# Half-size matmul slots beside a scan, q and k before the norm's sizes, and small VectorE operations that share a slot

### What does this kernel compute?

```python
# first recurrence: four derivatives for each of 128 steps, each needs the one before
def _derivative(q, p, drive, coupling, bias):
    i_couple = jnp.tanh(q) @ coupling.T
    dq = q - q ** 3 / 3.0 - p + drive + i_couple + bias
    dp = EPSILON * (q + ALPHA - BETA * p)
    return (dq, dp)
# x = x + ffn(q of every step); second recurrence, a GRU cell over x
    gi = x @ W_ih + b_ih
    gh = h @ W_hh + b_hh
    ...
    h_new = (1.0 - z) * n + z * h
# last layers: attention with decay over the GRU's outputs, 16 heads of 16
    h = _rmsnorm(x, qkv_norm_w, eps)
    qkv = h @ _weight_quant(qkv_w).T
    scores = jnp.einsum('bhtd,bhsd,hts->bhts', qi, ki, mask)
    intra = jnp.einsum('bhts,bhsd->bhtd', scores, vi)
    ...
    out = _rmsnorm(_rmsnorm(out, norm_w, 1e-06), proj_norm_w, eps) @ _weight_quant(proj_w).T
# then x = x + out, a causal convolution over the steps (16 taps), and a quantized feed-forward of 704
```

### What does the change do?

A unit's scores become two groups of 4 matmuls with a slot each, its values two of 6; v of a sequence takes four slots with one matmul each, not two with two. q and k no longer come after the sizes (row sums of squares) and their factors but ahead of them, and the sizes take two slots with two groups each, not four with one. Some small VectorE operations that follow one another (size_q and size_k, inverse and value_scale, the two of var, two of x_steps, two of h_steps) share a slot. From slot 512 on, where the first recurrence has ended, TensorE's work is placed in the first two slots of each step only. In half 1 the order of the matmuls stays as it was. The hunks in `scores` and `values` put `part` through: each half has two of the four `g`, waits are taken in part 0 and semaphores are raised in part 1.

```diff
@@ -1043,7 +1043,7 @@
 
     def taken(engine, name, slot):
         if engine == "pe":
-            return slot % (4 * TILE) in busy
+            return slot % 4 < 2 if slot >= 4 * S else slot % (4 * TILE) in busy
         return engine == "dve" and slot % (4 * TILE) in (tight_for_wide if name[0] in wide else tight)
 
     def place(engine, names, slot, before):
@@ -1052,7 +1052,8 @@
                 slot += gaps.get((before, engine), 1)
             while taken(engine, name, slot):
                 slot += 1
-            slots[name] = slot
+            for one in name if isinstance(name, list) else [name]:
+                slots[one] = slot
             before = engine
         return slot, before
 
@@ -1063,26 +1064,37 @@
         return at
 
     at = chain((first, None), ("pool", "constants"), ("act", ("squares", 0, 0), ("squares", 0, 1)),
-               ("dve", ("hn", 0, 0), ("hn", 0, 1), ("hn_mid", 0, 0), ("hn_mid", 0, 1), ("squares_mid", 0, 0),
-                ("squares_mid", 0, 1)), ("pe", *(("sizes", n) for n in range(2 * B))),
-               ("dve", "size_q", "size_k", "inverse", "value_scale"))
+               ("dve", ("hn", 0, 0), ("hn", 0, 1), ("hn_mid", 0, 0), ("hn_mid", 0, 1)))
+    split_at, pe_at = chain(at, ("dve", ("squares_mid", 0, 0), ("squares_mid", 0, 1))), at
     for n in range(8):
-        at = chain(at, ("pe", ("qk", n)), ("act", ("qk_hi", n)), ("dve", ("qk_split", n)))
+        if n >= 1 and slots["qk_split", n - 1] > pe_at[0]:
+            pe_at = (slots["qk_split", n - 1], "dve")
+        pe_at = chain(pe_at, ("pe", ("qk", n)))
+        act_at = chain(pe_at, ("act", ("qk_hi", n)))
+        split_at = chain(max(act_at, split_at), ("dve", ("qk_split", n)))
+    for n in range(2):
+        pe_at = chain(max((slots["qk_split", 7], "dve"), pe_at), ("pe", ("sizes", 2 * n)))
+        slots["sizes", 2 * n + 1] = slots["sizes", 2 * n]
+    at = chain(max(pe_at, split_at), ("dve", ["size_q", "size_k"]))
+    pe_at, at = at, chain(at, ("dve", ["inverse", "value_scale"]))
     for b in range(B):
-        at = chain(at, ("pe", ("v", b, 0), ("v", b, 1)), ("act", ("v_hi", b)), ("dve", ("v_split", b)))
+        pe_at = chain(pe_at, ("pe", *(("v", b, c, n) for c in range(2) for n in range(2))))
+        at = pe_at = chain(max(at, pe_at), ("act", ("v_hi", b)), ("dve", ("v_split", b)))
     for u in range(4 * B):
-        at = chain(at, ("pe", ("scores", u)), ("dve", ("decayed", u), ("pr_mid", u)), ("pe", ("values", u)))
-    at = chain(at, ("dve", "on"), ("act", ("ss", 1), ("ss", 0)), ("dve", ("var", 0), ("var", 1)), ("pool", "factor"),
+        at = chain(at, ("pe", ("scores", u, 0), ("scores", u, 1)), ("dve", ("decayed", u), ("pr_mid", u)),
+                   ("pe", ("values", u, 0), ("values", u, 1)))
+    at = chain(at, ("dve", "on"), ("act", ("ss", 1), ("ss", 0)), ("dve", [("var", 0), ("var", 1)]), ("pool", "factor"),
                ("dve", "y"), ("pe", "y_turned"), ("act", "y_hi"), ("dve", "y_mid"), ("pe", ("proj", 0), ("proj", 1)),
                ("dve", ("x3", 0), ("x3", 1)))
     chain(at, ("act", "x_half"), ("pe", "x3_turned"), ("act", "x_t"))
     at = chain(at, ("dve", *(("conv", tap, c) for tap in range(TAPS) for c in range(2))), ("pe", "conv_turned"),
-               ("dve", *(("x_steps", n) for n in range(4)), "xq"), ("pe", "xq_turned"), ("act", "xqt"))
+               ("dve", ("x_steps", 0), [("x_steps", 1), ("x_steps", 2)], ("x_steps", 3), "xq"), ("pe", "xq_turned"), ("act", "xqt"))
     for n in range(GATE_PARTS):
         at = chain(at, ("pe", ("gate_up", n)), ("dve", ("gate_up_scaled", n)))
         if n < 2:
             chain(at, ("act", ("th", n)))
-    at = chain(at, ("dve", ("gate_by_up", 0), ("gate_by_up", 1), *(("h_steps", n) for n in range(7)), ("h_rounded", 0),
+    at = chain(at, ("dve", ("gate_by_up", 0), ("gate_by_up", 1), *(("h_steps", n) for n in range(4)),
+                           [("h_steps", n) for n in range(4, 6)], ("h_steps", 6), ("h_rounded", 0),
                            ("h_rounded", 1)), ("act", "hq"), ("dve", "second_hq"),
                ("pe", *(("hq_turned", n) for n in range(3))), ("act", ("hqt", 0), ("hqt", 2)), ("dve", ("hqt", 1)),
                ("pe", *(("down", n) for n in range(IC // 2))), ("dve", "scaled", "o"))
@@ -2071,6 +2083,8 @@
             if n == 0:
                 pe.wait_ge(constants_ready, 3)
                 pe.wait_ge(squares_mid_ready, 2 if half == 0 else 6)
+                if half == 0:
+                    pe.wait_ge(qk_split, 8)
             area = place(ps, half, "sizes")
             area, tokens = ((area[b * T:(b + 1) * T, 0:1], steps(half)) if n % 2 == 0 else
                             (area[keys(half), 1 + b:2 + b], keys(half)))
@@ -2081,17 +2095,10 @@
             if n == 2 * B - 1:
                 mm.then_inc(sizes_done, 1)
 
-        if half == 0:
-            for n in range(2 * B):
-                yield slots["sizes", n]
-                sizes(n)
-
         for n in range(8):
             yield slots["qk", n]
             if n == 0:
                 pe.wait_ge(hn_mid_ready, 2 if half == 0 else 6)
-                if half == 0:
-                    pe.wait_ge(sizes_read, 2)
             if n >= depth(half):
                 pe.wait_ge(qk_split, 8 * half + n - depth(half) + 1)
             at = n % 2 * 512 + n // 2 * P
@@ -2100,61 +2107,66 @@
                     mm = nc.tensor.matmul(place(ps, half, "qk", n % DEPTH)[:, 0:N], w3[:, c, at:at + P], x[:, c, :, steps(half)],
                                           start=c == 0 and x is hn_hi, stop=c == 1 and x is hn_mid)
             mm.then_inc(qk_done, 1)
-        if half == 1:
-
-            for n in range(2 * B):
-                sizes(n)
+        for n in range(2 * B):
+            yield slots["sizes", n]
+            sizes(n)
         for b in range(B):
             for c in range(2):
-                yield slots["v", b, c]
-                if half == 0:
-                    pe.wait_ge(v_split if b else qk_split, b if b else 8)
-                for x in (hn_hi, hn_mid):
+                for n, x in enumerate((hn_hi, hn_mid)):
+                    yield slots["v", b, c, n]
+                    if half == 0 and c == 0 and n == 0:
+                        pe.wait_ge(v_split if b else sizes_read, b if b else 2)
                     mm = nc.tensor.matmul(place(ps, half, "v", b)[keys(half), 0:D], x[:, c, b, keys(half)],
                                           w3[:, c, 1024:1024 + D], start=c == 0 and x is hn_hi, stop=c == 1 and x is hn_mid)
             mm.then_inc(v_done, 1)
 
-        def scores(u):
+        def scores(u, part):
             b, j = unit(u)
-            if u == 0:
+            if u == 0 and part == 0:
                 pe.wait_ge(qk_split, 8 * half + 8)
                 pe.wait_ge(v_split, 2 * half + (2 if half == 0 else 0))
-            if u >= depth(half):
+            if u >= depth(half) and part == 0:
                 pe.wait_ge(pr_ready, half * UNITS + u - depth(half) + 1)
             both, first = heads(j)
-            for g in range(4):
+            for g in (2 * part, 2 * part + 1):
                 area = place(ps, half, "scores", u % DEPTH)[keys(half), g * T:(g + 1) * T]
                 nc.tensor.matmul(area, k_hi[both, g, b, keys(half)], q_both[both, g, b, :], start=True, stop=False)
                 mm = nc.tensor.matmul(area, k_mid[first, g, b, keys(half)], q_both[first, g, b, :], start=False, stop=True)
-            mm.then_inc(scores_done, 1)
-
-        def values(u):
+            if part == 1:
+                mm.then_inc(scores_done, 1)
+
+        def values(u, part):
             b, j = unit(u)
-            if u == 0:
+            if u == 0 and part == 0:
                 pe.wait_ge(v_split, 2 * half + 2)
-            if half == 0:
+            if part == 1:
+                pass
+            elif half == 0:
                 pe.wait_ge(pr_mid_ready, u + 1)
             elif u % 2 == 0:
                 pe.wait_ge(pr_mid_ready, UNITS + u // 2 + 1)
             else:
                 pe.wait_ge(pool_pr_mid_ready, u // 2 + 1)
-            for g in range(4):
+            for g in (2 * part, 2 * part + 1):
                 cols = slice((4 * g + j) * DH2, (4 * g + j + 1) * DH2)
                 area = place(ps, half, "o")[b * T:(b + 1) * T, cols]
                 for n, (w, x) in enumerate(((pr_hi, v_hi), (pr_hi, v_mid), (pr_mid, v_hi))):
                     mm = nc.tensor.matmul(area, w[keys(half), u % DEPTH, g, :], x[keys(half), b, cols], start=n == 0,
                                           stop=n == 2)
-            mm.then_inc(o_done, 1)
+            if part == 1:
+                mm.then_inc(o_done, 1)
 
         ahead = 0 if half == 0 else DEPTH - 1
-        for u in range(ahead):
-            scores(u)
+        for u, part in itertools.product(range(ahead), range(2)):
+            scores(u, part)
         for u in range(UNITS):
-            yield slots["scores", u]
-            if u + ahead < UNITS:
```

(12 more changed lines are left out.)

### What does the profiler show before the change?

One profiled execution on the slowest core, in us unless ns is written; L12 is line 12 of the kernel. 1 busy time (PEld: TensorE's weight loads), 2 busy tenths in 40 slices (PEclk: granted clock), 3 DMA queues, 4 the chain that ended last, 5 costly groups with the idle time before them and its releaser, 6 DMA issues.

```text
span 712.6 us, 42055 instructions; the slowest of 8 cores (709.0 to 712.6 us)
## 1 busy us (share of the span) xinstructions
PE 604.8 (85%) x16006; PEld 524.1 (74%) x16006; DVE 555.8 (78%) x3864; ACT 292.1 (41%) x1634; POOL 356.9 (50%) x1487
## 2 busy tenths in 40 slices
PE   7899764688989889888888899999999888988773
PEld 3346443688888888888878788888888888877661
DVE  4564758899888888887777788877878999887645
ACT  2455342344646336534334444433334444433211
POOL 4579784555554544455445455444445555452310
PEclk9999755555555555555555555555555555555557
DMA  6940000000000000000000000000000000000000
GB/s 175 304 116 2 1 1 2 4 5 4 5 5 5 5 5 5 5 5 4 5 5 5 5 4 5 5 4 6 4 5 5 5 4 5 5 5 12 1 1 8
DMA packets 4734, 13.49 MB, mean 19 GB/s; under 512 B 946, under 2 KB 2290, under 8 KB 4404
## 3 DMA queue, kind: packets, MB, share of 16 engines
q1 hardware_dynamic: 4384, 10.60, 5.1%
q10 hardware_dynamic: 148, 0.20, 0.1%
HBM read 10.54 MB, written 0.26 MB: 15 GB/s over the span
## 4 chain that ended last, share of the span: by engine, by line
DVE 37%; PE 24%; ACT 14%; issue 8%; POOL 1%; DVEq 0%; POOLq 0%
PE s_ps L1483 9%; ACT r_th L1378 8%; DVE r_rec L1706 8%; DVE r_rec L1695 8%; DVE r_th_mid L1681 5%; DVE r_rec L1687 4%; PE s_ps L1502 4%; ACT r_sq L1381 3%; DVE c_diff L1754 2%; PE s_ps L2145 2%; ACT c_n L1446 2%; PE s_ps L1572 2%; PE s_ps L1611 1%; PE s_ps L2180 1%; DVE c_n_in L1749 1%
## 5 line engine op out<-in xcount | busy, mean ns | idle before, releaser
L1483 PE MATMUL s_ps<-r_th,w_c_mid 128*128 128x2 bf16 x2048 | 177.2, 170 | 56.2 <-ACT r_th L1378 55.3
L1378 ACT ACTIVATE r_th<-r_rec 128x4 f32<-128x4 f32 x512 | 105.1, 205 | 248.4 <-DVE r_rec L1706 244.5
L1483 PEld LDWEIGHTS s_ps<-r_th,w_c_mid 128*128 128x128 bf16 x2048 | 136.1, 104 | 85.0 <-ACT r_th L1378 77.7
L1325 POOL TENSOR_TENSOR r_scaled<-r_coef,r_rec 128x8 f32<-128x8 f32 x512 | 102.3, 200 | 173.7 <-DVE r_rec L1695 89.4
L1483 PE MATMUL s_ps<-r_th,w_c_hi 128*128 128x2 bf16 x2048 | 166.6, 165 | 0.0
L1502 PE MATMUL s_ps<-hidden,w_hh_hi 128*128 128x2 bf16 x1536 | 145.6, 165 | 3.2 <-DVE hidden L1731 3.1
L1338 POOL TENSOR_TENSOR r_rec<-r_scaled,r_rec 128x8 f32<-128x8 f32 x512 | 104.7, 204 | 84.6 <-POOL r_scaled L1325 19.7
L1502 PE MATMUL s_ps<-hidden,w_hh_mid 128*128 128x2 bf16 x1536 | 145.3, 165 | 0.0
L1483 PEld LDWEIGHTS s_ps<-r_th,w_c_hi 128*128 128x128 bf16 x2048 | 141.6, 107 | 0.3
L1502 PE MATMUL s_ps<-c_h_mid,w_hh_hi 128*128 128x2 bf16 x1536 | 134.7, 165 | 0.0
L1483 PE MATMUL s_ps<-r_th_mid,w_c_hi 128*128 128x2 bf16 x2048 | 126.9, 166 | 0.5 <-DVE r_th_mid L1681 0.2
(11 more groups left out here) (343 smaller groups left out, 1560.4 us busy)
## 6 DMA issues: line engine op xcount, KB each, us to landing
l_w<-in_w_gate_up SPq DMA_DIRECT2D x1, 1408.0 KB, 18.6
g_w_f<-in_gate_w SPq DMA_DIRECT2D x1, 768.0 KB, 7.1
g_w_f<-in_up_w SPq DMA_DIRECT2D x1, 768.0 KB, 9.3
g_w_f<-in_down_w SPq DMA_DIRECT2D x1, 768.0 KB, 11.2
g_ih<-in_w_ih SPq DMA_DIRECT2D x1, 768.0 KB, 13.1
c_w<-in_w_hh SPq DMA_DIRECT2D x1, 768.0 KB, 14.3
l_qkv<-in_w_qkv SPq DMA_DIRECT2D x1, 768.0 KB, 20.3
l_w<-in_w_down SPq DMA_DIRECT2D x1, 704.0 KB, 19.7
```

The costliest lines, as they stand in the source:

```text
L1325: TT(scaled[:], coef[:, i], h_i, ALU.mult).then_inc(scaled_ready, 1)
L1378: nc.scalar.activation(th[:], q, ACT.Tanh).then_inc(tanh_ready, 1)
L1483: return nc.tensor.matmul(out[:, n * B:(n + 1) * B], w[:, m, n * P:(n + 1) * P], x[:, m], start=False, stop=True, skip_group_check=True)
```

### How long did it take before?

| | |
|---|---|
| median of 3 runs | 714.25 us |
| profiled execution's own time | 714.42 us |
| its span, slowest core (cores 709.0 to 712.6) | 712.6 us |
| TensorE busy with matmuls | 604.8 us (85%) |
| VectorE busy | 555.8 us (78%) |
| ScalarE busy / GpSimd busy | 292.1 us (41%) / 356.9 us (50%) |
| chain that ended last | VectorE 37%, TensorE 24%, ScalarE 14%, issue 8% |
| granted TensorE clock, 600 to 690 us | 0.50 |

### What was expected?

The prediction took the first recurrence's loop of state, tanh and coupling as the bound. Gains of 3.6 us (halves) and 0.7 us (v) less 0.4 us lost made 3.9 us: 710.4 us expected, range 709.0 to 712.3 us.

### Did it help?

Change in run time: -0.31%.

The kernel takes 712.33 us (median of 8 runs, 711.51 to 713.16) against 714.6 us before (8 runs), a ratio of 0.9969 with the 95% interval 0.996 to 0.9977: 2.3 us faster. That is the way that was forecast, but the gain was to be 3.9 us; the time is 1.9 us above the 710.4 us that were expected and 0.03 us above the end of the range. The profiled execution took 711.81 us.

What follows compares the result with a forecast made beforehand.

Steps and rivals of the forecast that it cites:

- 3.6 us gained by the halves: Attention's eight units beside the first recurrence: halved scores and values cut a unit's excess from 0.73 to about 0.28 us.
- 0.7 us gained on v: Slots behind v's matmuls: one matmul to a slot gives back about 0.7 us of v's about 1 us excess.
- 0.4 us lost by everything else: Sizes two groups to a slot, paired VectorE operations, two operations falling into feed-forward VectorE slots: about 0.4 us lost.
- the price of a half: Half of a unit's values holds TensorE about 0.37 us, leaving about 0.14 us excess in the first slot.
- What bounds the slots: First recurrence: the loop of state, tanh, coupling sets 1.00 us a slot; last-layer work that misses its gaps costs time.
- nearly nothing: Slots behind a unit's scores: halving makes their 0.22 us excess fall to nearly nothing.
- The tail: After the recurrence's end: longer slot list delays GRU cell and half 1; strongest way to be slower, 715.8 us; slower 0.03.
- The order gives nothing by itself: Order of q, k and the sizes in half 0: moves work between slots with room, gains nothing by itself.

Runs made afterwards that it cites:

- run 5: Not a run label: 'run' is a verb here; without the pairs half 0's list would go 5 slots past where half 1 begins; not measured.

### Why was the prediction right in its direction and wrong in its size?

The prediction was 3.9 us faster; 2.3 us were measured (714.6 to 712.33 us, ratio 0.9969, interval 0.996 to 0.9977). Main cause of the outcome: a slot of the scan becomes longer when TensorE's matmuls for the last layers no longer fit into its gap, and the halving spreads the attention's scores and values over twice as many slots. Attention beside the scan has eight units, each with its scores and its values; what they cost is counted as the length of their slots over the usual length at the same place of the 16-slot pattern (the excess). With both halves put back into one slot, and all else of the change kept, the kernel took 714.86 us (714.87 us before) and the eight units cost 5.84 us, just as before the change; halved they cost 3.36 us.

The forecast was a sum of three terms: 3.6 us gained by the halves, 0.7 us gained on v, 0.4 us lost by everything else. The traces give 2.9 us, 0.46 us and 1.15 us, together 2.2 us. Two terms failed most, the price of a half (0.7 us) and the losses (0.75 us).

- **What bounds the slots, and how much was to be had: right.** The loop of state, tanh and coupling sets the length, and the prediction put the units' excess at 5.8 us. The slots add up to 5.84 us. v was put at 1 us and had 1.15 us.
- **The gain of the halves: a step that failed.** The prediction had 0.45 us a unit. It took the values' excess as 0.51 us, by comparing a slot of 1.51 us with an undisturbed one of 1.00 us. But at this place of the pattern a slot usually takes 1.05 us, and at the values' other place whole values cost 0.40 us: 0.43 us on average (3.43 us for eight). Halved they still cost 0.24 us (1.90 us for eight), so the gain was 0.19 us a unit, where 0.27 to 0.32 us were forecast. What is left was foreseen nearly right, 0.14 us in the first slot and 0.08 us in the second of the unit looked at, but partly by luck, as two slips offset each other there: the undisturbed slot was taken 0.05 us too short and a half 0.05 us too short.
- **Why half a piece costs more than half.** The prediction had 0.37 us of TensorE for half of the values, half of 0.74 us; the trace has 0.42 us. The six matmuls start about 0.053 us apart, but the step into the group takes 0.10 us and the step from it to the coupling 0.13 us, and each group pays them in full. By the Trainium skill, TensorEngine Tiling (Array Packing), Key Properties, a change of tiling mode drains TensorE. The 0.13 us from a 64 by 64 to a 128 by 128 matmul agree with that. By the Trainium skill, TensorE: Matmul & The Clock Gate, Weight-path perf modes, the fast weight load is on when the number of weights is 128 and they aren't float32. Here twelve 128 by 128 matmuls take 0.32 us, 0.027 us each, and those with 64 weights start 0.053 us apart, which agrees with it.
- **The scores' halves: "nearly nothing" was too little, the gain came out by luck.** The prediction said that their excess of 0.22 us falls to nearly nothing. Half of the scores, four matmuls, holds TensorE for 0.34 us, which is more than the gap: in most places a half still adds 0.04 to 0.08 us, about 0.10 us a unit. But whole scores had cost 0.27 us a unit and not 0.22, so the halving gave 0.17 us a unit. With the scores whole and the values halved the slots behind scores cost 0.16 us a unit more than with both halved, and the kernel took 714.36 us.
- **The losses: the other step that failed, 0.4 us forecast, 1.15 us measured.** 0.42 us arose in the units' other slots, 0.36 us ahead of v's matmuls, 0.10 us behind the units and 0.28 us in the tail, the GRU's steps after the first recurrence has ended.
  - In the units, the halves move the operation that takes the rest of the probabilities into slots in which VectorE has the feed-forward's work. The prediction counted two operations that fall into such slots; of this one alone there are four after the change and one before. Moving the four on by one slot, and nothing else, shortened the slots from 288 to 511 by 0.38 us in sum, 0.11 us for each of three and 0.06 us for the fourth, so the change cost about 0.3 us by it. Another 0.15 us is one slot, 369, that has no excess before.
  - Ahead of v, 0.24 us stand behind the first two groups of the sizes (the sums of squares of q and k), which share a slot. Another 0.32 us stand in slot 304, which was 0.15 us too long before.
  - The tail was named as a danger and priced at nothing. Half 0's last operations fall on two steps of the GRU cell instead of one, 0.28 us more. Which of the placing rule and the one slot's delay makes it longer was not separated: every kernel that was run with the change or a part of it had both.
- **v: 0.7 us forecast for one matmul to a slot, 0.46 us measured (1.15 to 0.69 us).** The mechanism held: behind single matmuls of v the slots are at most 0.08 us too long, except slot 329 with 0.35 us. That slot is 0.37 us too long in the old order as well, where no matmul of the last layers stands ahead of it, and has almost no excess in the kernel before. Its cause stays open.
- **The order gives nothing by itself: right as said, but half of the story.** With the halves together, the order, v's slots and the pairs were worth nothing. With the halves apart but the old order and v in two slots the kernel took 713.47 us, and its slots were 1.05 us longer in sum than with the new order. The pairs also free the slots that the halves take: by the placing rule half 0's list without them would run 5 slots past the place where half 1 begins.

### What carries over to other kernels?

When work is put into the gaps of a loop, price a piece by what it holds the engine for, the step to and from it included, less the gap of that very slot; half a piece is more than half its price. Take the undisturbed slot from the same place in the pattern, not from its neighbour: here they differ by 0.05 us. Then list the slots engine by engine: here 0.41 us of VectorE work cost 0.11 us in one slot and nothing in the next. And where the slots repeat to 0.01 us, add up slot lengths by region: they resolved 0.4 us of 712, which the runs' own spread of over 1 us hides.

### What was not expected of the hardware?

Some single slots are longer in all six kernels and on all cores, ahead of the first changed instruction too: slot 140 by 0.37 us, slots 82 and 224 by 0.3 us each, over other slots at the same place of the pattern, which do the same work. Where the lists of the last layers differ such slots come and go, as slots 329 and 471, and slot 369, which is 1.31 us long with whole scores and halved values, 1.15 us in the kernel after and 1.00 us before. In the first of these its timeline shows VectorE idle for 0.35 us between two of its own operations:

```profile
497.52 0.17 DVE L1707 SCALAR_TENSOR_TENSOR r_rec<-r_rec 128x8 f32<-128x8 f32 x1 [0.35 <-DVE r_rec L1699]
```

No row names what it waited for beyond VectorE's own operation before. So what a slot computes does not explain them, and they make up part of the differences of 0.3 us between arrangements. Whether it is the place in the instruction stream was not tested; their cause stays open.
